# Attention over a dense adjacency: rows ordered by quarter, weight sums turned by a small product, the last sums finished in two pieces

**Trace summary.** The page is one execution under the profiler, slowest core; times in us unless marked ns, Lnnn a source line. Parts: engine busy times, 40 slices in busy tenths (PEclk is TensorE's granted clock), DMA queues, the critical chain, the costliest instruction groups (busy, mean ns, idle before and its releaser), DMA issues.

```text
span 170.4 us, 3195 instructions; the slowest of 8 cores (166.3 to 170.4 us)
## 1 busy us (share of the span) xinstructions
PE 145.3 (85%) x874; PEld 46.1 (27%) x874; DVE 137.8 (81%) x198; ACT 125.6 (74%) x136; POOL 95.6 (56%) x81
## 2 busy tenths in 40 slices
PE   0599397889499998599799999989999999999950
PEld 0336133322122333123233232322233221321120
DVE  0799671494996998766999999599999989999364
ACT  3133656669698995888899969899999895948511
POOL 3049700084524950801999993299859669888000
PEclk9999759999969999759999999999999999999995
DMA  3999999999899999999899999990000000000001
GB/s 119 219 291 344 316 324 358 343 341 291 257 304 356 322 312 331 339 334 325 297 312 359 301 337 328 335 334 38 2 4 0 0 0 0 4 2 0 0 0 63
DMA packets 10321, 36.39 MB, mean 214 GB/s; under 512 B 1216, under 2 KB 1472, under 8 KB 10304
## 3 DMA queue, kind: packets, MB, share of 16 engines
q1 hardware_dynamic: 10224, 36.18, 65.3%
q10 hardware_dynamic: 80, 0.02, 0.1%
HBM read 35.93 MB, written 0.26 MB: 212 GB/s over the span
## 4 chain that ended last, share of the span: by engine, by line
PE 50%; DMA 21%; ACT 12%; issue 6%; SPq 4%; DVE 4%; ACTq 0%; DVEq 0%
PE acc L799 27%; DMA adj_slots<-adj 21%; PE dens L812 14%; ACT weights L386 6%; PE spread L770 4%; ACT codes L356 4%; SPq L275 3%; DVE weights L591 2%; PE spread L785 1%; ACT shift_rows L373 1%; PE acc L826 1%; SPq L271 1%; PE dens L821 1%; DVE codes L578 1%; PE acc L832 1%
## 5 line engine op out<-in xcount | busy, mean ns | idle before, releaser
L321 POOL TENSOR_TENSOR codes<-codes,shift_rows 128x512 int32<-128x512 int32 x56 | 78.7, 1431 | 47.9 <-ACT shift_rows L373 30.1
L591 DVE SCALAR_TENSOR_TENSOR weights<-u_rows,v_cols,codes 128x1024 f32<-128x1024 f32 x64 | 79.6, 1274 | 1.5 <-DVE codes L578 0.8
L386 ACT ACTIVATE weights<-weights,bias_cols 128x1024 f32<-128x1024 f32 x64 | 71.7, 1142 | 9.5 <-DVE weights L591 8.6
L799 PE MATMUL acc<-weights,ent_sb 128*64 128x512 f32 x256 | 67.5, 626 | 3.7 <-ACT weights L386 3.5
L356 ACT ACTIVATE codes<-adj_slots 128x1024 bf16<-128x1024 int32 x40 | 41.4, 1048 | 13.1 <-DMA adj_slots<-adj 13.1
L812 PE MATMUL dens<-weights,ones 128*32 128x512 f32 x256 | 35.8, 633 | 0.0
L799 PEld LDWEIGHTS acc<-weights,ent_sb 128*64 128x64 f32 x256 | 16.1, 141 | 42.2 <-issue 40.6
L770 PE MATMUL spread<-codes,ladder 128*64 128x512 bf16 x128 | 19.7, 389 | 0.9 <-ACT shift_rows L373 0.5
L533 DVE TENSOR_SCALAR codes<-adj_slots 128x1024 bf16<-128x1024 int32 x24 | 17.8, 758 | 3.1 <-DMA adj_slots<-adj 3.0
L726 PE MATMUL acc<-ent_sb,ones 128*128 128x512 f32 x16 | 11.8, 900 | 1.7 <-DMA ent_sb<-ent 1.7
L765 PE MATMUL spread<-ones_bf,ladder 128*64 128x1 bf16 x80 | 7.3, 175 | 4.6 <-ACT codes L356 4.3
(11 more groups left out here) (102 smaller groups left out, 84.5 us busy)
## 6 DMA issues: line engine op xcount, KB each, us to landing
adj_slots<-adj SPq DMA_DIRECT2D x64, 512.0 KB, 10.4
ent_sb<-ent SPq DMA_DIRECT2D x4, 512.0 KB, 7.8
xs<-x SPq DMA_DIRECT2D x1, 256.0 KB, 3.2
out<-result SPq DMA_DIRECT2D x2, 128.0 KB, 1.8
params_sb<-params ACTq DMA_DIRECT2D x1, 16.5 KB, 3.3
```

Source lines behind the costliest of these rows:

```text
L321: pool.tensor_tensor(slot, slot, shift_rows[:, b % 2, :].bitcast(I32), ALU.add).then_inc(masked_pool, 1)
L386: nc.scalar.activation(w, w, ACT.Exp, bias=bias_cols[:, s:s + 1]).then_inc(weights_ready, 1)
L591: dve.scalar_tensor_tensor(out=weights[:, s % W_SLOTS, :], in0=u_rows[:, :], scalar=v_cols[:, s:s + 1], in1=codes[:, s % CODE_SLOTS, :], o ...
L799: last = pe.matmul(acc[b % 2][h * F:(h + 1) * F, :], ent[:, s, :], weights[:, s % W_SLOTS, h * BANK:(h + 1) * BANK], start=(s == FIRST[b]) ...
```

**Old kernel.**

- time, median of 3 runs: 171.9 us
- profiled execution, its time: 172.0 us
- profiled execution, span of the slowest core: 170.4 us
- spans of the 8 cores: 166.3 to 170.4 us
- PE busy: 145.3 us (85%)
- DVE busy: 137.8 us (81%)
- ACT busy: 125.6 us (74%)
- POOL busy: 95.6 us (56%)
- chain that ended last: PE, DMA, ACT, DVE: 50%, 21%, 12%, 4%

**Computes.**

```python
h = relu(layernorm(x))                       # x 8192 x 64
scores = (h @ W @ a1)[:, None] + (ent @ W @ a2)[None, :]
e = where(scores > 0, scores, 0.2 * scores)
e = where(adj > 0, e, -9e15)                 # adj 8192 x 8192 int32
h2 = softmax(e, axis=1) @ ent + h            # ent 8192 x 64
out = x + elu(h2)
```

**Modification.** The host orders the token columns of a tile by half and quarter: column block j holds token `j % 4 * 2 + j // 4` of each partition, so that turned sums come out in the order of the tokens and a half of the columns of the turned bank is a half of the tokens. The weight sums are no longer transposed and then reduced: they are multiplied by `pick`, a 128x2 matrix of 1/32 for the 64 partitions of a half and 0 for the others, so two columns per product come out finished. At the end the old `den` is put into the second `dens` bank by a product with the identity, and the last weight sums are added to it there. The last copy of `acc`, its turns and what follows go by halves, the second half's turns into another bank, and the quotient and the addition of `base` become one operation for each of the 8 token columns; the last two operations, `high` and `result`, are ordered by half, where both `high` came first before.

```diff
+        def token(j):
+            return j % HT * HALVES + j // HT
...
+            pool.memset(pick[:, :], 1.0 / 32).then_inc(pick_ready, 1)
+            pool.wait_ge(pick_ready, 1)
+            pool.affine_select(out=pick[:, 0:1], in_=pick[:, 0:1], compare_op=ALU.is_ge, fill=0.0,
+                               base=BINS - 1, pattern=[[0, 1]], channel_multiplier=-1).then_inc(pick_ready, 1)
+            pool.affine_select(out=pick[:, 1:2], in_=pick[:, 1:2], compare_op=ALU.is_ge, fill=0.0,
+                               base=-BINS, pattern=[[0, 1]], channel_multiplier=1).then_inc(pick_ready, 1)
...
-            copy_features(NB - 1)
+            for half in range(HALVES):
+                part = slice(half * BANK // 2, (half + 1) * BANK // 2)
+                nc.scalar.activation(acc_sb[:, part], acc[(NB - 1) % 2][:, part], ACT.Copy).then_inc(acc_copied, 1)
...
             def merge(b):
                 dve.wait_ge(dens_turned, b + 1)
-                done(dve.tensor_reduce(by_half(den_part[:, :] if b > 0 else den[:, :]), turned_dens(b), AX.X, ALU.add))
-                if b > 0:
-                    n_den = scale_den(b)
-                    dve.wait_ge(scaled, b)
-                dve.wait_ge(sums_turned, b + 1)
-                if b > 0:
-                    after(n_den)
-                    done(dve.tensor_tensor(den[:, :], den[:, :], den_part[:, :], ALU.add))
-                    dve.tensor_tensor(sums_by_half, sums_by_half, turned_sums(b), ALU.add).then_inc(merged, 1)
+                if b == 0:
+                    ...
+                else:
+                    after(scale_den(b))
+                    done(dve.tensor_tensor(den[:, :], den[:, :], turned_dens_ps[b % 2], ALU.add))
                     dve.wait_ge(scaled, b)
+                    dve.wait_ge(sums_turned, b + 1)
+                    dve.tensor_tensor(sums[:, :, :], sums[:, :, :], turned_sums(b), ALU.add).then_inc(merged, 1)
...
-            after(done(dve.tensor_reduce(by_half(den_part[:, :]), turned_dens(b), AX.X, ALU.add)))
-            after(done(dve.tensor_tensor(den[:, :], den[:, :], den_part[:, :], ALU.add)))
-            n_inv = done(dve.reciprocal(inv_den[:, :], den[:, :]))
...
+            dve.reciprocal(inv_den[:, :], turned_dens_ps[(NB - 2) % 2]).then_inc(inv_ready, 1)
             for h, rows in enumerate(halves):
+                dve.wait_ge(sums_turned, NB + h)
+                n_sums = done(dve.tensor_tensor(sums[:, rows, :], sums[:, rows, :],
+                                                last_turned[h].rearrange("p (t f) -> p t f", f=F), ALU.add))
+                dve.wait_ge(inv_ready, 1)
+                after(n_sums)
+                for t in range(h * HT, (h + 1) * HT):
+                    dve.scalar_tensor_tensor(out=sums[:, t, :], in0=sums[:, t, :], scalar=inv_den[:, t:t + 1],
+                                             in1=base[:, t, :], op0=ALU.mult, op1=ALU.add).then_inc(h_ready, 1)
...
+            def turn_dens(bank, first):
+                for q in range(HT):
+                    last = pe.matmul(turned_dens_ps[bank % 2][:, q * HALVES:(q + 1) * HALVES],
+                                     dens_sb[:, q * P:(q + 1) * P], pick[:, :],
+                                     start=first, stop=(first or q == HT - 1))
+                last.then_inc(dens_turned, 1)
+
+            def turn_sums(bank, first, n):
+                for q in range(n):
+                    last = pe.transpose(bank[:, q * P:(q + 1) * P], acc_sb[:, (first + q) * P:(first + q + 1) * P],
+                                        ident[:, :])
+                last.then_inc(sums_turned, 1)
...
             def turn(b):
                 pe.wait_ge(dens_copied, b + 1)
-                for q in range(HT):
-                    last = pe.transpose(turned_dens_ps[b % 2][:, q, :], dens_sb[0:DENS_ROWS, q * P:(q + 1) * P],
-                                        ident[0:DENS_ROWS, 0:DENS_ROWS])
+                turn_dens(b, True)
...
+            def take_old_den():
+                pe.wait_ge(den_ready, 1)
+                pe.matmul(turned_dens_ps[(NB - 2) % 2], ident[:, :], den[:, :], start=True, stop=False)
...
                 if s == NJ - 1:
+                    take_old_den()
                     sum_weights(s)
...
-            turn(NB - 1)
+            pe.wait_ge(dens_copied, NB)
+            turn_dens(NB - 2, False)
+            for h in range(HALVES):
+                pe.wait_ge(acc_copied, NB + h)
+                turn_sums(last_turned[h], h * HT // 2, HT // 2)
...
-        tiles = adj[rows].reshape(P, NT, P, NJ).transpose(3, 2, 1, 0)
+        tiles = adj[rows].reshape(P, HT, HALVES, P, NJ).transpose(4, 3, 2, 1, 0)
```

More of the change, by code:

```diff
@@ L172, in build_program @@
         ones_bf = sb("ones_bf", [P, 1], BF16)
+        pick = sb("pick", [P, HALVES])
         zeros_bf = sb("zeros_bf", [P, 1], BF16)
@@ L195, in build_program @@
         den = sb("den", [P, NT])
-        den_part = sb("den_part", [P, NT])
         inv_den = sb("inv_den", [P, NT])
@@ L213, in build_program @@
         ent_sum_ps = acc[1][:, :]
-        DENS_ROWS = P // 4 * 3 + 1
-        turned_dens_ps = [bank[:, 0:HT * DENS_ROWS].rearrange("p (q g) -> p q g", g=DENS_ROWS) for bank in dens]
+        turned_dens_ps = [bank[:, 0:NT] for bank in dens]
+        last_turned = [acc[NB % 2][:, 0:BANK // 2], spread[:, 0:BANK // 2]]
         counts = spread[:, 0:BANK]
         totals_ps = spread[:, BANK:BANK + 1]
-        level_ps = spread[:, BANK + NT:BANK + 2 * NT].rearrange("p (q h) -> p q h", h=HALVES)
+        level_ps = spread[:, BANK + NT:BANK + 2 * NT]
         params_here, x_here = sem("params_here"), sem("x_here")
@@ L225, in build_program @@
         stored = sem("stored")
+        pick_ready, den_ready, inv_ready = sem("pick_ready"), sem("den_ready"), sem("inv_ready")
         ident_ready, ident_bf_ready, ones_ready = sem("ident_ready"), sem("ident_bf_ready"), sem("ones_ready")
@@ L411, in _ @@
                     copy_features(k)
-            copy_features(NB - 1)
+            act.wait_ge(features_summed, NB)
+            act.wait_ge(sums_turned, NB - 1)
+            for half in range(HALVES):
+                part = slice(half * BANK // 2, (half + 1) * BANK // 2)
+                nc.scalar.activation(acc_sb[:, part], acc[(NB - 1) % 2][:, part], ACT.Copy).then_inc(acc_copied, 1)
             for half in range(HALVES):
                 rows = slice(half * HT, (half + 1) * HT)
-                act.wait_ge(h_ready, half + 1)
+                act.wait_ge(h_ready, HT * (half + 1))
                 nc.scalar.activation(low[:, rows, :], sums[:, rows, :], ACT.Exp).then_inc(low_exp, 1)
@@ L430, in after @@
                 dve.wait_ge(setup_step, n)
-            def by_half(cols):
-                return cols.rearrange("p (h q) -> p h q", h=HALVES)
             def multiply(first, n):
@@ L541, in shift_chain @@
                     dve.wait_ge(level_done, b + 1)
-                    level = level_ps.rearrange("p q h -> p h q")
-                    top = by_half(top_level[:, :])
+                    level, top = level_ps, top_level[:, :]
                     if b == 0:
@@ L605, in copy_dens @@
                 dve.tensor_copy(dens_sb[:, :], dens[b % 2][:, :]).then_inc(dens_copied, 1)
-            def turned_dens(b):
-                return turned_dens_ps[b % 2][:, :, 0:DENS_ROWS:P // 4].rearrange("p q (h k) -> p h q k", h=HALVES)
             def turned_sums(b):
-                return acc[b % 2][:, :].rearrange("p (q h f) -> p h q f", h=HALVES, f=F)
-            sums_by_half = sums[:, :, :].rearrange("p (h q) f -> p h q f", h=HALVES)
+                return acc[b % 2][:, :].rearrange("p (t f) -> p t f", f=F)
             def scale_den(b):
@@ L622, in merge @@
                 dve.wait_ge(dens_turned, b + 1)
-                done(dve.tensor_reduce(by_half(den_part[:, :] if b > 0 else den[:, :]), turned_dens(b),
-                                                AX.X, ALU.add))
-                if b > 0:
-                    n_den = scale_den(b)
-                    dve.wait_ge(scaled, b)
-                dve.wait_ge(sums_turned, b + 1)
-                if b > 0:
-                    after(n_den)
-                    done(dve.tensor_tensor(den[:, :], den[:, :], den_part[:, :], ALU.add))
-                    dve.tensor_tensor(sums_by_half, sums_by_half, turned_sums(b), ALU.add).then_inc(merged, 1)
-                else:
-                    dve.tensor_copy(sums_by_half, turned_sums(b)).then_inc(merged, 1)
+                if b == 0:
+                    done(dve.tensor_copy(den[:, :], turned_dens_ps[0]))
+                    dve.wait_ge(sums_turned, 1)
+                    dve.tensor_copy(sums[:, :, :], turned_sums(0)).then_inc(merged, 1)
+                else:
+                    after(scale_den(b))
+                    done(dve.tensor_tensor(den[:, :], den[:, :], turned_dens_ps[b % 2], ALU.add))
+                    dve.wait_ge(scaled, b)
+                    dve.wait_ge(sums_turned, b + 1)
```

(46 more changed lines are left out.)

**Effect.** The edit cost 1.2% of the run time.

The changed kernel takes 174.08 us (median of 4 runs, 173.61 to 174.99), the kernel before 172.17 us in the same comparison; the ratio is 1.0115, with a 95% interval from 1.0073 to 1.0157. That is slower by about 2.0 us, between 1.3 and 2.7 us. The ratios leave out runs in a slower state, such as one of the kernel before at 184.97 us; the medians in us hold all runs.

A forecast was written before the change was run, and what follows sets the result against it. Behind the last transfers TensorE was taken to bound nearly all, then a serial end through ScalarE, turns and VectorE. 0.4 + 0.2 - 0.3 + 0.9 = 1.2 us, less 0.3: 0.9 on 171.9, so 172.8 us, between 171.7 and 173.8.

The forecast's parts named there:

- The cost of one turn: TensorE's turn of the weight sums: four fp32 products in place of four transposes, about 0.9 us against 0.49 us.
- Carrying the den: On TensorE at the end: carrying the old den into PSUM was to cost another 0.2 us.
- two passes for each product: On TensorE: a real fp32 product takes two passes; eight products left sixteen records near 0.11 us each.
- the dearer turn: Turn by products in the last stage that TensorE bounds: 0.4 us more; at the end it eats part of the earlier start.
- The gain from shorter merges: On VectorE: one small reduction fewer per merge was to give back perhaps 0.3 us.
- The finish: VectorE's last operations by halves: each half 0.42 + 0.2 + 0.6 us, last two operations 2.0 us; 4.4 us, 0.9 more.
- an earlier start: At the end: first half of the sums reaches VectorE some 0.5 us earlier; about 0.3 us left after the dearer turn.

**Why the prediction was wrong.**

**The main cause** is the product that took the place of the transposes of the weight sums. A turn (the step after each block that lays tokens on the partitions) takes TensorE 0.98 us for the weight sums in place of 0.49, and the new product that carries the old den into the last turn's bank adds 0.32 us. TensorE sets the length of three stretches, counted from one copy of the weight sums to the next: from the second copy to the third, the fourth and the fifth. They grew from 35.45 to 36.17, from 26.10 to 26.65 and from 17.43 to 18.11 us (medians of eight cores): 0.72 + 0.55 + 0.68 = 1.95 us. With the transposes, their reduction and the old way of den put back and all else kept they were 35.44, 26.10 and 17.43 us. VectorE's finish is a second cause with 0.76 us (5.50 to 6.26 us from the last copy of the weight sums to the start of the second result).

**The direction was right, the size less than half.** Forecast were 0.9 us more, 172.8 us, with 173.8 us as the upper end. Measured were 174.08 us and a ratio of 1.0115, some 2.0 us.

**The cost of one turn was right.** It was put at 0.9 us from eight records at 0.11 us, against 0.49 us for four transposes, and measured 0.98 us. Carrying the den was put at 0.2 us and measured 0.32 us. The prediction spoke of two passes for each product; what the runs show is two records, and whether one record is one pass they do not show.

**The step that failed was to count the dearer turn only once on the way to the end**, in the last stage that TensorE bounds, for 0.4 + 0.2 us. The turns in the two stretches before were put at nothing, without a reason, and added 0.72 and 0.55 us. Both were TensorE's too: busy 34.14 of 35.40 and 26.10 of 26.10 us on a core of the kernel before. The second of them lies wholly behind the last transfers (DMA share 0.00), where the prediction itself said that the chain of waits is nearly all TensorE. The first ran under the transfers, with the DMA engines 90% busy, and grew all the same: on one core the time from its first product of the features to the first one behind its turn went from 6.89 to 7.45 us, 0.56 us more. Only the first turn of all, in the stretch from the first copy to the second (26.97 us before, 26.83 after), added nothing that shows; before the change that stretch varies between cores from 25.3 to 28.7 us, where the later ones agree within 0.2 us.

**The gain from shorter merges did not come.** For it 0.3 us were subtracted, as a merge (the addition of a block's turned sums) needs a VectorE operation less. In the stretch from the third copy to the fourth TensorE is busy all the time, 26.10 of 26.10 us before and 26.60 of 26.60 after. It grew by 0.55 us, which is what a turn grew on TensorE (0.93 to 1.48 us with the features' part). Nothing is left there that a shorter merge gave back.

**The finish was foreseen, in part by luck.** It was put 0.9 us longer, at 4.4 us, and measured 4.43 us in place of 3.48, 0.95 us more. Its parts missed and made up for each other: each half was put at 1.22 us up to its last small operation and took 1.31, the last two operations of both halves were put at 2.0 us and took 1.81. With the order of whole halves put back and the eight small operations kept the finish took 3.66 us, and with the wide operations as well 3.43 us. So 0.77 us came from the order, in which each half waits for its own result, and 0.23 us from the small operations. From the end of the last product of the features to VectorE's first addition 1.62 us (163.09 to 164.71) became 1.45 (163.75 to 165.20): an earlier start of 0.17 us, where 0.3 us were subtracted for it.

**What the totals say.** With only the finish put back the ratio to the kernel before was still 1.0115 (1.0060 to 1.0170); with only the transposes back 1.0035 (0.9992 to 1.0078); with both back 0.9960 (0.9921 to 0.9998). By these ratios the turns are worth 0.80 and 1.55 points of a per cent and the finish 0 and 0.75, each uncertain by some 0.6 points, too much to size the shares. The spans of all eight cores, averaged over the runs that the ratios use, scatter less: 168.9 us for the kernel before, 171.0 for the changed one, 170.2 with the finish put back, 169.4 with the transposes put back, 168.5 with both and 170.5 with only the order of the finish. By them the turns cost 1.6 and 1.7 us (171.0 - 169.4 and 170.2 - 168.5), the finish 0.8 and 0.9 us (171.0 - 170.2 and 169.4 - 168.5), and the rest of the change (the order of rows, the small matrix, the last copies and turns in two pieces) gives back 0.4 us (168.9 - 168.5): 2.1 us in all. The changed kernel's four runs belong to another comparison than the other runs, so the differences from it are a little less sure.

**What stays open.** The stretches and the finish add up to 2.7 us and the time moved by 2.0, at the edge of the interval. Of the difference 0.15 us came back behind the second result: from its end to the end of the span 2.25 us became 2.10 (medians). For the rest there is only the scatter of the cores, which reach the first of the three stretches at moments that differ by 4 us within one run (79.1 to 83.3 us before). Of the 0.72 us in that stretch the turn explains 0.56; the rest sets in some 32 us into the stretch, and its cause is open, as is that of one core which took 38.15 us there. In the last of the three the turn and the carried den come to 0.55 + 0.32 us, and 0.68 showed: eight products of the features, which took 2.09 us before, took 1.90.

**What to carry to other kernels.**

Count a new cost once for every stretch that its engine bounds. Take the stretches one by one and lay the engine's busy time against their length: a stretch with busy transfers can be another engine's all the same. On TensorE count the records and weight loads of a small fp32 product, not its columns; here four products of two columns cost twice four transposes of 97 (0.98 against 0.49 us). On VectorE let two independent halves alternate, so that one runs while the other's result is written; here finishing one half first cost 0.77 us in a finish of 3.66 us.

**What the runs showed of the hardware.**

A product of bf16 with the same shapes is far cheaper. In the kernel before, the products of line 779 (found levels, 128x128 weights and two moving columns) read thus:

```profile
L779 PEld LDWEIGHTS spread<-parity,found x20: 94/97/117, 30.2 to 130.8; 128*128 128x128 bf16 x20
L779 PE MATMUL spread<-parity,found x20: 163/164/188, 30.2 to 130.9; 128*128 128x2 bf16 x20
```

A weight load takes 97 ns against 192 ns in the fp32 products of the changed kernel, and four products have four records, not eight; they stand in the chain of waits with 0.18 to 0.24 us per four, against 0.98 us. The Trainium skill, "TensorE: Matmul & The Clock Gate", section "Weight-path perf modes — Fast Weight Load (FWL) and DoubleRow", says that full loads of 128 columns go faster when the type is not fp32, about twice as fast when measured. The trace agrees for these products: 192 / 97 = 2.0. The fp32 loads of the transposes lie between, at 142 ns.

A wait on VectorE for its own result costs time. In the run with only the order of the finish put back, additions of 128x256 that do not need each other start 0.34 us apart (165.59 and 165.93 us). In the changed kernel the operation that waits for such an addition starts after 0.52 us (165.20 and 165.72 us). The two last operations of each half show the same: `result`, which waits for its `high`, starts after 0.53 us (167.82 and 168.35 us), and the next `high`, which does not wait for that `result`, after 0.34 us (168.69 us). The Trainium skill, "VectorE: DVE Perf Modes", section "The DRAIN you can't avoid", tells of eight copies that took the same time with a semaphore after each as with one at the end. Where an operation waits for the semaphore of the one before, this trace differs: the wait costs 0.18 us, and the measurement decides here.
